# Small attention by halves of queries, with the routing around it moved inside its blocks

**Trace summary.** One profiled execution on the slowest core, in us unless ns is written; L12 is line 12 of the kernel. 1 busy time (PEld: TensorE's weight loads), 2 busy tenths in 40 slices (PEclk: granted clock), 3 DMA queues, 4 the chain that ended last, 5 costly groups with the idle time before them and its releaser, 6 DMA issues. The chain is left out here.

```text
span 1979.6 us, 33012 instructions
## 1 busy us (share of the span) xinstructions
PE 1729.2 (87%) x13936; PEld 688.2 (35%) x13936; DVE 1062.5 (54%) x1482; ACT 1173.5 (59%) x1355; POOL 89.8 (5%) x95
## 2 busy tenths in 40 slices
PE   1648898998887175899999999999999999999968
PEld 0622222222221163633333333333333333333336
DVE  3042222222122205747777767776767676768766
ACT  1349999999998133365555555555555555555532
POOL 4230000000000312000000000000000000000000
PEclk7869999999999587899999999999999999999989
DMA  6100000000000112000000000000000000000000
GB/s 190 44 16 1 1 1 1 1 1 1 1 1 1 52 39 57 1 1 1 1 1 1 1 2 1 2 1 1 1 1 1 1 1 1 1 1 1 1 2 22
DMA packets 35821, 22.76 MB, mean 11 GB/s; under 512 B 12370, under 2 KB 32476, under 8 KB 35664
## 3 DMA queue, kind: packets, MB, share of 16 engines
q1 hardware_dynamic: 33616, 16.61, 3.2%
q0 software_dynamic: 2048, 3.93, 0.7%
HBM read 13.46 MB, written 7.34 MB: 11 GB/s over the span
## 5 line engine op out<-in xcount | busy, mean ns | idle before, releaser
L1317 ACT ACTIVATE s_a_probs<-banks 128x1024 f32<-128x1024 f32 x512 | 524.7, 1025 | 425.8 <-PE banks L1419 425.8
L1419 PE MATMUL banks<-s_a_q_rows,s_a_k_rows 64*64 64x512 f32 x4096 | 534.7, 592 | 2.1 <-PEq L1136 1.8
L1446 PE MATMUL banks<-s_a_probs,s_a_values 64*64 64x512 f32 x4096 | 532.8, 591 | 0.7 <-DVE s_a_weighted L1358 0.7
L1389 DVE TENSOR_TENSOR s_a_part_sum<-s_a_probs,s_a_part_sum 128x1024 f32<-128x1024 f32 x384 | 452.6, 1220 | 76.4 <-ACT s_a_probs L1317 76.4
L908 ACT ACTIVATE s_a_probs<-banks 128x1024 f32<-128x1024 f32 x512 | 475.4, 1068 | 20.0 <-PE banks L997 20.0
L1018 PE MATMUL banks<-s_a_probs,a_v_strip 128*32 128x512 f32 x2048 | 274.7, 608 | 0.3 <-ACT s_a_probs L908 0.3
L1446 PEld LDWEIGHTS banks<-s_a_probs,s_a_values 64*64 64x64 f32 x4096 | 153.6, 133 | 288.5 <-issue 265.3
L1419 PEld LDWEIGHTS banks<-s_a_q_rows,s_a_k_rows 64*64 64x64 f32 x4096 | 150.3, 133 | 260.4 <-issue 248.6
L997 PE MATMUL banks<-s_a_q_rows,s_a_k_rows 32*128 32x512 f32 x1024 | 130.6, 498 | 56.7 <-ACT s_a_probs L908 48.5
L1362 DVE RECIPROCAL s_a_inverse<-banks 128x512 f32<-128x512 f32 x32 | 107.4, 3357 | 90.3 <-PE banks L1459 90.3
L997 PEld LDWEIGHTS banks<-s_a_q_rows,s_a_k_rows 32*128 32x128 f32 x1024 | 49.3, 182 | 271.9 <-ACT s_a_probs L908 267.9
(11 more groups left out here) (328 smaller groups left out, 1290.5 us busy)
## 6 DMA issues: line engine op xcount, KB each, us to landing
t_w_all<-in_L_ffn_w_dram SPq DMA_DIRECT2D x1, 2048.0 KB, 11.8
x_tokens<-in_L_attn_x_dram SPq DMA_DIRECT2D x4, 256.0 KB, 3.5
t_slot_rows_a<-s_t_token_rows_a SPq DMA_DIRECT2D x1, 1024.0 KB, 5.0
t_w_all<-in_L_ffn_w_dram SPq DMA_DIRECT2D x2, 512.0 KB, 6.2
s_t_dispatched_rows_a<-t_slot_rows_a SPq DMA_DIRECT2D x4, 256.0 KB, 3.6
t_expert_rows_a<-s_t_expert_rows_a SPq DMA_DIRECT2D x8, 128.0 KB, 1.8
t_slot_rows_b<-s_t_token_rows_b SPq DMA_DIRECT2D x1, 1024.0 KB, 4.5
s_t_dispatched_rows_b<-t_slot_rows_b SPq DMA_DIRECT2D x4, 256.0 KB, 3.5
```

The lines of the kernel that those rows point to most:

```text
L1317: nc.scalar.activation(probs[:, n % PROBS, :, :], ps[:, bank:bank + 2, :], ACT.Exp, scale=SCALE)\
L1389: nc.vector.tensor_tensor(part_sum[:, j % 2, :, :], probs[:, (it * NT + j) % PROBS, :, :], other, ALU.add)\
L1419: ins = nc.tensor.matmul(ps[half(c), bank, :], k_rows[half(s), par, kt * P + D * c:kt * P + D * (c + 1)], q_rows[half(s), it % 2, :], star ...
L1446: last = nc.tensor.matmul(ps[half(s), ACC + r, :], values[half(r), pair % 2, j, half(s)], probs[half(r), n % PROBS, s, :], start=(j == 0), ...
```

**Timings so far.**

| what | value |
|---|---|
| median of 3 runs | 1980.76 us (1979.98 to 1980.82) |
| the profiled execution | 1981.29 us, its span 1979.6 us |
| mean granted TensorE clock | 0.949 of full speed |
| PE busy | 1729.2 us (87%) |
| ACT busy | 1173.5 us (59%) |
| DVE busy | 1062.5 us (54%) |
| POOL busy | 89.8 us (5%) |
| small attention's exponentials, L908 | 512, 475.4 us busy, 20.0 us idle before them, for PE's scores |

**Reference program.**

```python
x = x + 0.5 * _L0_ffn_ref(_layernorm(x), wg, w1, b1, w2, b2)   # expert layer a
x = x + _L0_attn_ref(_layernorm(x), Wk, Wq, Wo, bo)            # small attention
x = x + 0.5 * _L0_ffn_ref(_layernorm(x), wg, w1, b1, w2, b2)   # expert layer b
x = x + 0.5 * _L1_ffn_ref(_layernorm(x), ...)
x = x + _L1_attn_ref(_layernorm(x), ...)
x = x + 0.5 * _L1_ffn_ref(_layernorm(x), ...)

def _L0_ffn_ref(x, wg, w1, b1, w2, b2):      # 8 experts, hidden 512, 256 slots each
    gates = softmax(x @ wg); idx = argmax(gates)
    location = cumsum(one_hot(idx), axis=0) - 1          # over the tokens, in order
    keep = location < 256
    h = gelu(dispatched @ w1 + b1); expert_out = h @ w2 + b2
    return gate * expert_out of the token's slot, or 0 if not kept

def _L0_attn_ref(x, Wk, Wq, Wo, bo):         # 16 heads of 8; the values are x @ Wk too
    k = v = heads(x @ Wk); q = heads(x @ Wq)
    attn = softmax(q @ k.T * 128 ** -0.5)
    return (attn @ v) @ Wo + bo
```

**Modification.** The blocks of the small attention go by halves: all four groups of heads for query chunks 0 and 1 (blocks 0 to 7, the chunk alternating), then for chunks 2 and 3 (blocks 8 to 15). The keys of all groups are kept; the queries have two buffers of one chunk. The indirect gather of layer a's rows moves into the attention's block. Chunk 0 is added to x, normalized, transposed and projected before the first scores; chunks 1 to 3 follow on VectorE and TensorE inside block 0. This normalization takes no square root of ScalarE: VectorE makes 1/std by an integer guess and three Newton steps. Block 1 projects five row tiles, blocks 2 to 5 three, the others one, block 15 none. The masks, the bound on the scores, the copied weights and the value strips are made in the stage of layer a. Layer b is normalized, routed and scattered by chunk: chunks 0, 1 and 2 inside blocks 7, 8 and 15, chunk 3 behind the last block. Layer b's slot rows in DRAM are cleared in the stage of layer a. The expert matmuls of both layers are as they were. The guarded branches are not taken here.

```diff
...
+class ChunkNorm:
...
+    def statistics(self, dve, c):
+        k = self.k
+        for t in range(c * TPC, (c + 1) * TPC):
+            last = k.nc.vector.bn_stats(k.stats[:, t, :], k.x[:, t, :])
+        self.link(dve, last)
+    def scale(self, dve, c):
+        nc, k = self.k.nc, self.k
+        for i in range(TPC):
+            last = nc.vector.bn_aggr(self.mv[:, i, :], k.stats[:, c * TPC + i, :])
+        self.link(dve, last)
+        self.link(dve, nc.vector.tensor_scalar(self.var[:], self.mv[:, :, 1], EPS, None, ALU.add))
+        self.link(dve, nc.vector.tensor_scalar(self.bits[:], self.var[:].bitcast(I32), 1, None, ALU.logical_shift_right))
+        nc.vector.tensor_scalar(self.half[:], self.var[:], 0.5, None, ALU.mult)
+        self.link(dve, nc.vector.tensor_scalar(self.rstd[:].bitcast(I32), self.bits[:], -1.0, self.GUESS, ALU.mult, ALU.add))
+        for _ in range(3):
+            self.link(dve, nc.vector.tensor_tensor(self.square[:], self.rstd[:], self.rstd[:], ALU.mult))
+            self.link(dve, nc.vector.tensor_tensor(self.square[:], self.square[:], self.half[:], ALU.mult))
+            self.link(dve, nc.vector.scalar_tensor_tensor(out=self.rstd[:], in0=self.square[:], scalar=1.5,
+                                                          in1=self.rstd[:], op0=ALU.subtract, op1=ALU.mult))
+    def rows(self, dve, c, out):
+        for i in range(TPC):
+            last = self.k.nc.vector.tensor_scalar(out[:, i, :], self.k.x[:, c * TPC + i, :], self.mv[:, i, 0:1],
+                                                  self.rstd[:, i:i + 1], ALU.subtract, ALU.mult)
+        return last
...
+    def choose(self, dve, g, logits, view):
...
+        self.link(dve, nc.vector.tensor_reduce(view(row_max), logits, X_AXIS, ALU.max))
+        nc.vector.tensor_tensor(view(shifted), logits, view(broadcast_last(row_max, E)), ALU.subtract)\
+            .then_inc(self.shift_ready, 1)
+        dve.wait_ge(self.ex_ready, g + 1)
+        self.link(dve, nc.vector.tensor_reduce(best_ex, ex, X_AXIS, ALU.max))
+        self.link(dve, nc.vector.tensor_tensor(score, ex, broadcast_last(best_ex, E), ALU.is_equal))
+        self.link(dve, nc.vector.tensor_tensor(score, score, k.rank[:, tiles, :], ALU.mult))
+        self.link(dve, nc.vector.tensor_reduce(best_rank, score, X_AXIS, ALU.max))
+        self.link(dve, nc.vector.tensor_tensor(mask[:, :, 1:self.tiles + 1].rearrange("p e t -> p t e"), score,
+                                               broadcast_last(best_rank, E), ALU.is_equal))
+        nc.vector.tensor_tensor_scan(before[:].rearrange("p e t -> p (e t)"), keep[:].rearrange("p e t -> p (e t)"),
+                                     mask[:].rearrange("p e t -> p (e t)"), 0.0, ALU.mult, ALU.add)\
+            .then_inc(self.mask_ready, 1)
...
+    def place(self, dve, g, counts):
...
+        mine = self.mask[g][:, :, 1:self.tiles + 1]
+        self.link(dve, nc.vector.tensor_tensor(self.own_base[:], k.base_slot[:, :, 0:self.tiles], mine, ALU.mult))
+        nc.vector.tensor_reduce(base_own, self.own_base[:].rearrange("p e t -> p t e"), X_AXIS, ALU.add)
+        dve.wait_ge(self.counts_ready, g + 1)
+        nc.vector.tensor_tensor(self.own[:], counts.rearrange("p (e t) -> p e t", e=E), mine, ALU.mult)\
+            .then_inc(self.counts_read, 1)
+        dve.wait_ge(self.counts_read, g + 1)
+        self.link(dve, nc.vector.tensor_reduce(cnt_own, self.own[:].rearrange("p e t -> p t e"), X_AXIS, ALU.add))
+        nc.vector.tensor_scalar(keep, cnt_own, float(CAP), None, ALU.is_lt)
+        self.link(dve, nc.vector.tensor_tensor(slot, cnt_own, base_own, ALU.add))
+        self.link(dve, nc.vector.scalar_tensor_tensor(out=slot, in0=slot, scalar=-float(self.NOWHERE), in1=keep,
+                                                      op0=ALU.add, op1=ALU.mult))
+        nc.vector.tensor_scalar(self.slot_index[:, tiles], slot, float(self.NOWHERE), None, ALU.add)\
+            .then_inc(self.slot_ready, 1)
+        self.link(dve, nc.vector.tensor_reduce(row_sum, self.ex[:, tiles, :], X_AXIS, ALU.add))
+        self.link(dve, nc.vector.reciprocal(r_sum, row_sum))
+        self.link(dve, nc.vector.tensor_tensor(gate, best_ex, r_sum, ALU.mult))
+        self.link(dve, nc.vector.tensor_scalar(self.half_gate[:, tiles], gate, 0.5, None, ALU.mult))
...
+    def scatter(self, pool, g):
+        pool.wait_ge(self.slot_ready, g + 1)
+        for t in range(g * self.tiles, (g + 1) * self.tiles):
+            self.k.nc.gpsimd.indirect_dma_start(
+                self.slot_rows[:, :], bass.IndirectOffsetOnAxis(self.slot_index[:, t:t + 1], 0), self.k.t1_xn[:, t, :],
+                None, bounds_check=S - 1, oob_is_err=False).then_inc(self.scattered, 16)
+    def gather(self, pool):
+        for t in range(NT):
+            self.k.nc.gpsimd.indirect_dma_start(
+                self.k.token_rows[:, t, :], None, self.expert_rows[:, :],
+                bass.IndirectOffsetOnAxis(self.slot_index[:, t:t + 1], 0), bounds_check=S - 1, oob_is_err=False)\
+                .then_inc(self.returned[t // TPC], 16)
...
+    def update(self, dve, c):
+        k, nc = self.k, self.k.nc
+        dve.wait_ge(self.returned[c], TPC * 16)
+        for t in range(c * TPC, (c + 1) * TPC):
+            last = nc.vector.scalar_tensor_tensor(out=k.x[:, t, :], in0=k.token_rows[:, t, :],
+                                                  scalar=self.half_gate[:, t:t + 1], in1=k.x[:, t, :],
+                                                  op0=ALU.mult, op1=ALU.add)
+        self.link(dve, last)
...
+def experts_a(k):
...
+            for layer in (top, k.top_b):
+                sp.dma_start(layer.slot_rows.rearrange("(t p) m -> p t m", p=P), k.token_rows[:])\
+                    .then_inc(layer.slots_zero, 16)
+                if layer is top:
+                    load_expert_weights(k, sp)
...
+            top.scatter(pool, 0)
+            small.copies(pool)
+            small.strips(pool)
...
+            top.choose(dve, 0, gate_logits(k), by_chunk)
+            top.place(dve, 0, counts)
+            small.bound(dve)
+            net.outputs(dve)
...
+            top.count(pe, 0, counts)
+            small.bound_columns(pe)
+            net.matmuls(pe)
...
+def experts_b(k):
...
+            net.transfers(sp)
...
+    ROUTED = {NI // 2 - 1: 0, NI // 2: 1, NI - 1: 2}
+    def place_of(it):
+        half, rest = it // (NI // 2), it % (NI // 2)
+        return 2 * half + rest % 2, rest // 2
+    tiles = [(KEYS, 0, 0), (QUERIES, 0, 0), (KEYS, 0, 1), (KEYS, 0, 2), (KEYS, 0, 3)]
+    made_in = []
+    for it in range(NI):
+        made = []
+        if it + 1 < NI:
+            qc, g = place_of(it + 1)
+            made.append((QUERIES, it + 1, qc))
+            if it % 2 and it < NI // 2 - 1:
+                made += [(KEYS, g, c) for c in (range(NCH) if it == 1 else (2, 3))]
+            elif it % 2 == 0 and 0 < it < NI // 2 - 2:
+                made += [(KEYS, g + 1, 0), (KEYS, g + 1, 1)]
+        made_in.append(range(len(tiles), len(tiles) + len(made)))
+        tiles += made
...
+            pool.wait_ge(first.stored, E * 16)
+            first.gather(pool)
+            for c in range(NCH):
+                pool.wait_ge(xn_ready, c + 1)
+                rows = k.x[:, c * TPC:(c + 1) * TPC, :]
+                nc.gpsimd.tensor_tensor(rows, rows, k.a0_bo[:].unsqueeze(1).to_broadcast([P, TPC, M]), ALU.add)\
+                    .then_inc(bias_added, 1)
+            pool.wait_ge(second.slots_zero, 16)
+            for c in range(NCH):
+                second.scatter(pool, c)
...
+            act.wait_ge(turned, 1)
+            nc.scalar.activation(k.xnT[:, 0:CH], ps[:, 3, :], ACT.Copy).then_inc(xT0_ready, 1)
+            for n in range(2):
+                act.wait_ge(projected, n + 1)
+                nc.scalar.activation(rows_of(n), ps[:, n, :], ACT.Identity, scale=w.sign[:, n:n + 1])\
+                    .then_inc(signed_ready, 1)
+            act.wait_ge(w.strip_zero, 2)
+            act.wait_ge(v_projected, 1)
+            nc.scalar.activation(strip_of(0), values_in(2), ACT.Copy).then_inc(v0_taken, 1)
             for n in range(TOTAL):
+                if n // JT in ROUTED and n % JT == 2 * 13:
+                    second.weigh_gates(act, ROUTED[n // JT])
...
+            second.weigh_gates(act, NCH - 1)
...
+            def normalize(c):
+                norm.scale(dve, c)
+                if c >= 2:
+                    dve.wait_ge(turned, c - 1)
+                norm.rows(dve, c, xn[:, c % 2, :, :]).then_inc(xn_ready, 1)
+            def arrive(c):
+                first.update(dve, c)
+                norm.statistics(dve, c)
+            def turn_in(c):
+                dve.wait_ge(turned, c + 1)
+                nc.vector.tensor_copy(k.xnT[:, c * CH:(c + 1) * CH], ps[:, EPI, :]).then_inc(xT_ready, 1)
+            def values(c):
+                dve.wait_ge(v_projected, c + 1)
```

(214 more changed lines are left out.)

631 lines of the change are left out of this document (303 added, 328 removed).

**Outcome.** The kernel now needs 0.65% less time.

The changed kernel takes 1966.87 us as a median (1965.63 to 1968.22), beside 1980.37 us for the kernel before on the same chip. The ratio is 0.9935, with a 95% interval of 0.9917 to 0.9952: 13.5 us less, where 29.3 were forecast. The profiled execution has a span of 1965.8 us, 13.8 under the 1979.6 of before.

A forecast was written before the change was run, and what follows sets the result against it. The prediction took ScalarE's exponentials to bound the small attention inside its blocks, with the change acting only on the serial stretches around them. It summed 1980.8 - 14 (front) - 15 (end) = 1951.5 us, between 1942 and 1963.

The forecast's parts named there:

- the two large gains: Serial stretches around the small attention: first exponential 28 us earlier at the front, 21 us less at the end.
- the first exponential at about 113 us, 28 us earlier: Front of the attention: after chunk 0's rows arrive, some 15 us of adding, norm, transposes and projections precede the first exponential.
- VectorE's serial work for each later chunk stalls block 0 by 14 us in all: Block 0: a chunk feeds 7.7 us of exponentials but takes 12 to 13 us, giving three stalls of 4 to 5 us.
- The forecast's way to a slower kernel: Block 0: TensorE stays at low clock, DVE chain and in-order waits cost over 20 us per chunk; near 1990 us, chance 0.04.
- blocks 7 and 8 lose 1 to 2 us each: Blocks 7 and 8: routing before the accumulator copy costs 1 to 2 us of ScalarE's time in each.
- block 15 holds the last copy back by 3 us: Block 15: the routing's last dozen steps of 0.2 us delay the accumulator copy by about 3 us at the very end.
- from the last addition to layer b's transposes 26 us instead of 47: Behind the attention: one chunk left, about 14 us norm, gate and routing, 5 scatters, 6 to 7 boundary and load; 21 less.
- The forecast's two nets, 14 and 15 us: Front: 28 us earlier less 14 of stalls, net 14 less; end: 21 less minus routing delays before the copies, net 15 less.

**Why the prediction was right in direction and wrong in size.**

The kernel became faster, as forecast, and the two large gains were sized well. The size of the whole was wrong: 13.5 us instead of 29.3, and the time lay 4 us above the range. The main cause is that the 15 attention blocks behind the first (block 0) took 19.0 us longer, where about 6 us were forecast. Most of that is short holes in TensorE's work, made by VectorE doing routing or projection work before it copies the accumulator, and TensorE's granted clock, which fell behind most of them.

- **Forecast: the first exponential at about 113 us, 28 us earlier.** Measured 115.5, 26.0 earlier. From the first gather it took 21.2 us instead of 50.2, 29.1 less. Right.
- **Forecast, without a word on it: nothing changes ahead of the first gather.** Missed, +3.1 us. The change clears layer b's slot rows in DRAM early, behind layer a's expert weights; SyncE hung 11.97 us in that issue, and all engines waited for it at the block boundary. With that transfer issued later it took 0.39 us, the first gather came 2.45 us earlier, and the kernel took 1963.62 us, 3.2 less by the ratios, whose intervals overlap.
- **Forecast: VectorE's serial work for each later chunk stalls block 0 by 14 us in all.** Measured 16.8: block 0 took 50.4 us instead of 33.5. The waits for VectorE are there, and the size is 3 us too small; the low clock inside the block was left out of the sum. At a mean granted clock of 0.86 this block took 50.4 us; in two traces with the same code in it, at 0.89, it took 47.4 and 47.5, which is the 14 us forecast. With one Newton step instead of three in this norm it took 47.0 at a clock of 0.85, and TensorE's waits for the normalized rows fell from 3.9 us (2.7 to 4.0 in the traces with three) to 0.4. The forecast's way to a slower kernel, each chunk held up by over 20 us, did not come.
- **Forecast: blocks 7 and 8 lose 1 to 2 us each, since the routing stands before the copy of the accumulator.** This is the step that failed most. They lost 4.0 and 4.4 us and block 9 another 0.8. The order was seen, but two terms were left out of the sum. One is the low clock behind each hole of 1.9 us: the granted clock falls to the lower level, 1.2 GHz (0.57 of full on average over 4 us), and eight matmuls take 1.94 us instead of 1.06. The other is the routing's own work in these blocks, about 1.6 us in each. With the copy of the accumulator put before the placing of the tokens, and all else the same, the clock stayed at 1.00 behind blocks 7 and 8, blocks 7 to 9 took 7.2 us less, and the kernel took 1959.48 us, 6 less by the ratios. Up to 0.9 of the 7.2 may be another stretch at the low clock, ahead of the copy in block 7, which some traces with the old order have and some have not. With holes of 2.15 us put into six blocks that route nothing, each cost 3.4 us, 21 us together; with holes of 0.7 us the clock stayed at 1.00 and each cost 0.3 to 0.4 us.
- **Not in the forecast: blocks 1 and 2, +5.2 us.** Block 1 has five row tiles to project, the last behind its last key tile, and VectorE splits that tile before it copies the accumulator: TensorE stands for 1.8 us, and its clock was low behind that hole. This is read from the trace; no run changed this order.
- **Forecast: block 15 holds the last copy back by 3 us.** Measured 3.6 us more in that block. The size came out, with luck in it: the order accounts for only 2.0 of them, between the finished sum and the copy, and the rest is the routing's other work.
- **Forecast: from the last addition to layer b's transposes 26 us instead of 47.** Measured 25.1. Right. With layer b routed behind the attention instead, the kernel took 1973.49 us, so the routing by chunk brought 6.3 us net; the traces show 20.8 gained behind the attention and 14.0 paid inside it.

The forecast's two nets, 14 and 15 us, give 1951.8 us and not the 1951.5 stated, so 29.0 us were forecast by its terms. The sum of the misses: 3.1 ahead of the gather, 2.8 in block 0, 13.0 in the blocks behind it and 0.2 behind the last copy, less 1.1 between the gather and the first exponential, and less 2.9 that the stages behind layer b's first transposes were faster. That is 15.1 us, beside the 15.2 between 29.0 and the 13.8 of the two spans. For the 2.9 no reason was found; in the seven traces of the changed kernel and its variants those stages took between 1283.6 and 1286.4 us, so they scatter by as much.

The Trainium skill, in the page "TensorE: Matmul & The Clock Gate", section "What's actually happening", says that TensorE's clock has two levels and that a gate chooses between them by how busy the engine has lately been. By that, a hole can cost more than it lasts; the traces agree, with 1.5 us on top of a hole of 1.9, and none on top of one of 0.7.

**What to carry to other kernels.**

Where two engines keep each other busy with only two or three steps of slack, work that is moved into the loop is not free because there is idle time on average: look at which instruction of the loop it stands in front of in the in-order stream. Put the release of the shared buffer first and the guest's work behind it, and price a hole in TensorE's work by what the trace shows of the clock behind it, not only by its length. A large transfer that nothing needs soon should not be issued behind other large ones on an engine that has to reach a block boundary.

**What was not expected of the hardware.**

- The same hole does not always bring the clock down. Between blocks 1 and 2 TensorE stood for 1.79 us in both the changed kernel and the one in which VectorE copies the accumulator before it places the tokens, whose code is the same there. In the changed kernel the clock was 0.50 right behind it, and block 2 took 32.9 us; in the other it stayed at 1.00, and block 2 took 31.4. So the clock alone was worth 1.5 us. In the seven traces that have this hole, the block behind it took 32.8 to 32.9 us five times and 31.4 twice. Behind the holes of 1.9 to 2.2 us the clock fell every time, behind those of 0.7 us never. Windows of the first, then of the second, all engines:

```profile
201.00:203.00 2.00, 1.87 (x10) 0.21 (x11) 0.08 (x1) 0.32 (x1) 0.00 (x0) 0.50 0.00 0
```

```profile
200.50:203.00 2.50, 2.50 (x18) 0.65 (x14) 0.00 (x0) 1.92 (x2) 0.00 (x0) 1.00 0.00 0
```

- The issue of a 1 MB transfer takes SyncE between 0.39 and 11.97 us, depending on what is queued ahead of it. That the queue was full is argued from this, and no counter of it was read.
